# Moving a row-number computation of a graph kernel's second edge stage from GpSimd to VectorE

### What does this kernel compute?

```python
x = _layernorm(x + _L0_gnn_ref(x, src, dst, ...))                        # h = segment_sum(x[src], dst) @ W.T + b
x = _layernorm(x + _L1_gnn_ref(x, edge_attr_3, edge_weight, src, dst, ...))
...
def _L1_gnn_ref(node_feats, edge_vec, edge_length, senders, receivers, ...):
    ...
    ss = xs[senders]                      # xs = scalars @ W_up0, xv = vectors @ W_up1
    vv = xv[senders]
    m0 = w[:, 0] * ss
    m1 = w[:, 1][:, :, None] * ss[:, :, None] * Y1[:, None, :]
    m2 = w[:, 2][:, :, None] * vv
    m3 = w[:, 3] * (jnp.einsum('emc,ec->em', vv, Y1) / SQ3)
    ...
    msg_s = jax.ops.segment_sum(mid_s, receivers, num_segments=num_nodes)
    msg_v = jax.ops.segment_sum(mid_v, receivers, num_segments=num_nodes)
    ...
```

### What does the change do?

`s1_redirect` moves from GpSimd's turn (after the inverse square root, ahead of the next gather) to the head of VectorE's turn, with its waits. Its operation becomes a maximum instead of an integer addition, since stage 0 now stores the absolute row number, copied as a float, in number 128 of the row instead of a difference. All else stays.

```diff
@@ block.gpsimd
-            def s1_redirect(g, u, use):
-                pool.wait_ge(*segd[1]["src_in"][u](16 * G * (use + 1)))
-                reuse_dma(pool, s1d["moved_st"], u, use)
-                pool.tensor_tensor(moved[u][:, :], bW[u][:, :, D].bitcast(I32), idx[u][:, 0:G], ALU.add).then_inc(s1["redirect"].sem, 1)
-
             def s1_step(at):
                 at(3, rsqrt(0, s1, 1, 1.0, LN_EPS))
-                at(0, s1_redirect)
                 at(-1, gather_src(1, x1_table, s1["tr"]))
@@ block.vector, rows_to_write
                     if k == 0:
-                        dve.tensor_tensor(bW[u][:, :, D].bitcast(I32), tile_no[:, tiles_of(g)], dst_col[u][:, :], ALU.subtract)
+                        dve.tensor_copy(bW[u][:, :, D], tile_no[:, tiles_of(g)])
@@ block.vector, stage 1
+            def s1_redirect(g, u, use):
+                dve.wait_ge(*segd[1]["src_in"][u](16 * G * (use + 1)))
+                reuse_dma(dve, s1d["moved_st"], u, use)
+                dve.tensor_tensor(moved[u][:, :], bW[u][:, :, D], idx[u][:, 0:G], ALU.max).then_inc(s1["redirect"].sem, 1)
+
             def s1_step(at):
+                at(0, s1_redirect)
                 at(1, s1_messages)
                 at(2, s1_y)
                 at(2, statistics(0, bA2, s1, 1, s1["y"]))
```

### What did one profiled run look like?

The page is one execution under the profiler, slowest core; times in us unless marked ns, Lnnn a source line. Parts: engine busy times, 40 slices in busy tenths (PEclk is TensorE's granted clock), DMA queues, the critical chain, the costliest instruction groups (busy, mean ns, idle before and its releaser), DMA issues. The chain is left out here.

```text
span 3789.9 us, 64655 instructions
## 1 busy us (share of the span) xinstructions
PE 2723.7 (72%) x12966; PEld 1848.1 (49%) x12966; DVE 2462.1 (65%) x9365; ACT 1690.3 (45%) x3631; POOL 2818.0 (74%) x3395
## 2 busy tenths in 40 slices
PE   0699999999966666666647666666675887787776
PEld 0466666666633333333326665554553544554543
DVE  5699999999845555555546677656663555555554
ACT  0587888888733333333321222234442344334433
POOL 3688888888767777777765555478885777777775
PEclk9999999999955555555558889889997888898888
DMA  3433444444333444444435556555552222222221
GB/s 102 104 139 139 144 144 143 141 139 139 128 99 114 121 116 120 119 120 122 125 97 142 153 150 154 137 143 151 150 153 67 67 65 67 68 75 69 70 71 43
DMA packets 390947, 436.72 MB, mean 115 GB/s; under 512 B 112259, under 2 KB 242982, under 8 KB 390898
## 3 DMA queue, kind: packets, MB, share of 16 engines
q1 hardware_dynamic: 339570, 339.86, 30.0%
q0 software_dynamic: 50176, 95.81, 10.4%
q10 hardware_dynamic: 1152, 0.52, 0.1%
HBM read 236.45 MB, written 207.38 MB: 117 GB/s over the span
## 5 line engine op out<-in xcount | busy, mean ns | idle before, releaser
L673 POOL TENSOR_TENSOR rstd<-vv,neg_half 128x4 f32<-128x4 f32 x637 | 663.8, 1042 | 53.1
L714 POOL DMA_INDIRECT bA<-x_table,idx x392 | 380.4, 971 | 133.0 <-issue 109.0
L1638 DVE SCALAR_TENSOR_TENSOR sums<-mask,sums,ps 128x128 f32<-128x128 bf16 x980 | 307.6, 343 | 175.1 <-PE ps L1126 158.4
L851 ACT ACTIVATE bF<-bA,shifts,rstd 128x128 f32<-128x128 f32 x392 | 161.4, 482 | 373.2 <-DVE shifts L1696 373.1
L1518 DVE SCALAR_TENSOR_TENSOR bA<-ps,rstd,bD 128x128 f32<-128x128 f32 x392 | 110.4, 344 | 316.5 <-POOL rstd L673 316.5
L714 POOL DMA_INDIRECT bW<-x_table,idx x196 | 195.3, 996 | 92.9 <-issue 48.5
L1493 DVE TENSOR_REDUCE mv<-square 128x4 f32<-128x512 f32 x294 | 197.1, 671 | 92.8 <-ACT square L860 92.8
L1135 PE MATMUL ps<-emb_row,m 8*64 8x512 f32 x98 | 96.0, 1080 | 217.4 <-DVE emb_row L1663 217.4
L743 POOL DMA_INDIRECT out<-bF,scat x196 | 195.9, 999 | 70.3 <-issue 57.1
L671 POOL TENSOR_SCALAR vv<-mv 128x4 f32<-128x4 f32 x637 | 126.0, 198 | 161.9 <-DVE mv L1493 85.2
L714 POOL DMA_INDIRECT bA<-in_x,idx x196 | 193.8, 989 | 70.4 <-issue 64.6
(11 more groups left out here) (264 smaller groups left out, 8244.4 us busy)
## 6 DMA issues: line engine op xcount, KB each, us to landing
x_table<-bF SPq DMA_DIRECT2D x196, 256.0 KB, 2.0
x_table<-bW SPq DMA_DIRECT2D x98, 264.0 KB, 2.4
bA<-in_x SPq DMA_DIRECT2D x98, 256.0 KB, 3.0
x_table<-bD SPq DMA_DIRECT2D x98, 256.0 KB, 2.7
out<-bO SPq DMA_DIRECT2D x98, 256.0 KB
mask<-goes_on_line SPq DMA_DIRECT2D x196, 128.0 KB
bS<-same_run SPq DMA_DIRECT2D x98, 256.0 KB
dst_row<-in_dst_line SPq DMA_DIRECT2D x49, 256.0 KB
```

The lines of the kernel that those rows point to most:

```text
L673: pool.tensor_tensor(rstd[n][u][:, 0, :], vv[n][u][:, 0, :], neg_half[:, 0:G], ALU.pow).then_inc(s[f"rs{m}"].sem, 1)
L714: pool.indirect_dma_start(out=buf[u][:, j, :], out_offset=None, in_=table_, in_offset=bass.IndirectOffsetOnAxis(ap=idx[u][:, col + j:col + ...
L851: last = act.activation(target[u][:, j, :], source[u][:, j, :], ACT.Identity, bias=shifts[u][:, j:j + 1], scale=rstd[n][u][:, 0, j:j + 1])
L1638: dve.scalar_tensor_tensor(sums[h][u][:, j, :], mask[u][:, j, :], before, ps[u][b][:, j, :], ALU.mult, ALU.add).then_inc(s["sums"].sem, 1)
```

### How long did it take before?

| | before |
|---|---|
| time, median of 3 | 3795.82 us (3791.67 to 3799.73) |
| profiled execution | 3791.67 us, span 3789.9 us |
| mean granted TensorE clock | 0.821 |
| busy PE / DVE / ACT / POOL | 72% / 65% / 45% / 74% |
| DMA | 115 GB/s mean, 436.72 MB |
| stage 1, from the first to the last row-number operation | 1983.4 to 2442.9 us |

### What was predicted before the run?

It took a two-group loop through VectorE's landing wait and SyncE's index load to bound the second edge stage: 43 groups +6 us, first five about -9, drain about +5, sum +2 to +3; predicted 3799 us, range 3778 to 3826.

### Did it help?

The edit cost 0.85% of the run time.

| | before | after |
|---|---|---|
| time, median of 4 | 3797.78 us (3791.67 to 3803.08) | 3828.64 us (3826.0 to 3837.46) |
| ratio to before | 1 | 1.0085 (95% interval 1.0066 to 1.0104) |
| profiled execution, span | 3789.9 us | 3817.4 us |
| mean granted TensorE clock | 0.821 | 0.82 |
| row-number operation, first to last start | 1983.4 to 2442.9 us | 1981.1 to 2462.6 us |

The kernel became slower by 0.85%, about 31 us. The prediction said 3799 us, at most 3826.

What follows compares the result with a forecast made beforehand.

Steps and rivals of the forecast that it cites:

- exchanges one wait for another: Second edge stage: GpSimd's landing wait goes, VectorE's longer loop binds; period 9.57 to 9.7 us, 43 groups at +0.13, +6 us.
- the path from the landing to the issue of the index load: Second edge stage loop: redirect and copy 0.45 us, to ACTIVATE of t-3 4.4, ACTIVATE 1.65, until SyncE's load issue 1.7.
- the first stage's operation: First stage, VectorE's operation of 0.16 us: only changes its kind, no time effect counted.
- the way to slower: Second edge stage: index loads take 4 us behind stores, period 10.3 us, about 3828 us; slower overall given 0.35.
- the drain: End of the second edge stage: last landing stands a turn ahead of its messages, costing about 5 us.
- its way to faster: Second edge stage: landings shorten once GpSimd runs ahead, period 9.2 us, about 3782 us; faster overall given 0.23.
- the index load's 2.5 us: Second edge stage loop: from SyncE's issue of the index load of t+2 until its gather starts, 2.5 us.
- gathers: Second edge stage loop: GpSimd's issuing of a group's four gathers, put at 5.2 us.
- landing: Second edge stage loop: time for the issued gathers to land, put at 3.3 us.
- queueing: Second edge stage: index load queues behind 256 KB stores, lifting the period from 9.6 to say 9.7 us.
- the fill: First five groups of the second edge stage, before any store holds SyncE: about 9 us sooner.

### Why was the prediction wrong?

**The main cause of the slowdown.** Moving the row-number computation to the head of VectorE's turn closes a loop over two groups: VectorE stops for the landing of gather t, then makes messages and the last ACTIVATE of group t-3, SyncE issues the index load of t+2 behind the store of that ACTIVATE's result, and gather t+2 cannot start before. The loop's parts add up to 20.05 us, 10.0 per group, where GpSimd's own wait had held the kernel before to 9.57. With the index load alone put ahead of the store the changed kernel took 3729.58 us, 1.7% less than the kernel before; with the redirect (the row-number operation) alone moved behind the messages it took 3735.18 us. Either link taken out turns 31 us of loss into some 60 us of gain, so the loop is the cause, and not the work that VectorE was given (0.16 us a group).

**What was right.** The prediction said that the change exchanges one wait for another: GpSimd set free, and a longer loop through VectorE's stop, the ACTIVATE, SyncE's order and the index load. That is the mechanism that the runs show, link by link. It put the path from the landing to the issue of the index load at 8.2 us; it measures 0.54 + 4.33 + 1.83 + 1.48 = 8.18. It called the first stage's operation neutral; stage 0's scatters took 874.1 us before and 874.0 after. It named as the way to slower that index loads would take 4 us behind 256 KB stores, and they took 3.99. That it gave 3828 us for this case, and 3828.64 was measured, is in part luck: its period of 10.3 us over 43 groups, with its own terms for the first groups (-9) and the drain (+5), adds up to 3823 us (and its way to faster to 3776, not 3782); the measured step was shorter, 10.17 us, and the first groups gained less. The range that it stated ended at 3826 us, below the 3828 us of this slower case.

**The step that failed: the index load's 2.5 us.** The time from the issue of the index load to the gather was taken from the start of the stage, where SyncE had no other load or store of the stage under way: issue at 1974.37, gather at 1976.90. In the steady state, with the DMA engines more than half busy (share 0.53 from 2050 to 2350 us) and the store of 256 KB issued 1.5 us ahead on the same queue, it took 3.99 us in the mean. The packet records of the trace (the load is 128 packets of 32 bytes) show where: over groups 5 to 48 the first packet started 1.06 us after the issue and the last ended after 2.20 us, against 0.95 and 1.2 us at the quiet start. So the load hardly waited ahead of its first packet. Its packets were spread out, which is most of the first microsecond; the other 0.5 us lie between the last packet and the gather and stay open.

Issued from ScalarE's queue and ahead of the store, the same load took 3.45 us, its last packet ending after 1.80 us: queue and earlier place together account for about 0.5 of the missing 1.5 us, and the other microsecond stays even then; that it comes from the load on the shared engines was not tried by itself. In the kernel in which SyncE issued the load ahead of the store, but behind its four loads of 128 to 256 KB, the first packet started only 3.29 us after the issue. The Trainium skill ("DMA: Bandwidth & Descriptors", section "Queues, rings and completion order") states that each DMA engine consumes the descriptors of one ring in order, and that SyncE and ScalarE each own one ring on each of the same 16 engines. The 3.29 us behind the four loads of the same queue agree with the first half; the microsecond that stays from ScalarE's queue is at least no contradiction to the second.

The other terms erred the other way: gathers 4.94 for 5.2 us, landing 2.94 for 3.3. In sum the loop is 20.05 us where 19.2 was predicted. The prediction had allowed 0.1 us per group for queueing; it was 0.75. The measured step per group is 10.17 us in groups 5 to 48, about 0.15 more than half of the summed parts, which stays open.

**The second step that failed: the fill.** Over the first five groups, ahead of the first stores, the new order was to gain 9 us. The sixth redirect came 44.0 us after the first, in place of 47.7: a gain of 3.7 us. The early gathers waited for transposes and for indices even without a store ahead of them: gathers 3 to 5 each started 4 to 7 us after their index load was issued. The drain was about right: 5 us predicted, 6.1 measured.

**The sum again with measured sizes.** 43 steps at +0.60 us are +26, the fill -3.7, the drain +6: 28 us, the difference of the two profiled executions (27.5; the medians lie 31 us apart). The prediction had +6, -9 and +5.

### What carries over to other kernels?

When a wait moves to another engine, follow what that engine does behind it all the way round: to the loads that the next wait depends on, in the program order of the queue that issues them. A small load that unlocks a later stage should not be issued behind a store that waits for this turn's result; here that order was free in the kernel before, where the load went out 8.7 us ahead of its gather, and cost some 95 us in the changed kernel, where nothing of that was left. And take the latency of a transfer from the stretch in which it will run, not from the quiet start of a stage.

### What did the runs show that was not expected?

- The load that had 8.7 us of slack in the kernel before was worth nothing there to move (it even cost 15 us, 3808.41 against 3792.94) and was worth 2.5% in the changed kernel (0.9834 in place of 1.0085 of the time of the kernel before): the same edit has opposite signs, by which loop binds.
- VectorE's copy of four numbers per partition in stage 0 took 390 ns where the subtraction in its place had taken 157, although it does less. It lies on no path that counts. The view of that line:

```profile
L1613 DVE COPY bW<-tile_no x49: 137/390/418, 1092.9 to 1961.8; 128x4 f32 x44, 128x4 f32<-128x4 f32 x5
```

  The trace shows with what the slow ones end. All 41 copies that took over 200 ns end within 0.04 us of the end of the gather instruction that GpSimd was executing. The six that began 0.50 us or less after the start of such an instruction took 0.16 us and ended well before it. The subtraction in the kernel before, at the same place beside the same gathers, was over some 0.24 us before the gather's end. A slow copy, both instructions ending at 1510.89 (timeline, start us and duration us):

```profile
1509.90 0.99 POOL L714 DMA_INDIRECT bC<-in_x,idx  x1 [0.30 <-issue]
1510.50 0.39 DVE L1613 COPY bW<-tile_no 128x4 f32 x1
```

- The granted TensorE clock between 2050 and 2350 us was 0.87 both before and after (1 is 2.4 GHz; the stretch alternates between that level and 1.2 GHz). It was 0.97 with the index load ahead of the store, 0.99 with the load from ScalarE's queue and 0.96 with the redirect behind the messages, where TensorE did 1623, 1632 and 1566 matmuls in the 300 us against 1294 in the changed kernel. That the higher clock is a part of why these three ran 5 to 28 us below what was expected of them was not tried by itself.
